# Softmax reciprocals taken in the attention stage, and a closing stage that divides from PSUM

### Which function is being tuned?

```python
b, s, d = x.shape
qkv = jnp.einsum('bsd,ed->bse', x, qkv_w) + qkv_b
...
scores = jnp.einsum('bhqe,bhke->bhqk', q, k) * scale
attn = jax.nn.softmax(scores, axis=-1)
out = jnp.einsum('bhqk,bhke->bhqe', attn, v)
out = jnp.transpose(out, (0, 2, 1, 3)).reshape(b, s, d)
out = jnp.einsum('bsd,ed->bse', out, proj_w) + proj_b
...
x = _layernorm(x + _L0_attn_ref(x, ...), axis=-1)
```

### Which lines change?

In the attention stage the row of sums in `o_sb` is first gathered by four small DMA transfers into `total` (each head's 512 sums lie on 32 partitions of 16), VectorE takes the reciprocal of 128x16 at turns 11 (of the iteration before, second half) and 15 (of this one, first half), and one DMA transfer stores it to DRAM. The store of the first half is issued ahead of the shift rows and no longer behind them. In the closing stage the loads bring reciprocals, the spread matmul reads them as loaded, VectorE multiplies the features by the spread's PSUM bank, ScalarE normalizes with a scale and an offset, GpSimd keeps the bias and the root, and stores are issued with a lag of four chunks, where it was three.

```diff
 attn_core
+    INVERT_AT = (11, 15)
...
             def store(t, k, qc):
                 sp.wait_ge(o_read, t * 2 + qc + 2)
...
                 for h in range(4):
+                    sp.dma_start(total[qc][32 * h:32 * h + 32], o_sb[qc][32 * h + EA:32 * h + EA + 1]
+                                 .rearrange("j (r f) -> j r f", f=EA)).then_inc(gathered[qc], 16)
+                for h in range(4):
                     sp.dma_start(feats[EA * h:EA * (h + 1)], o_sb[qc][32 * h:32 * h + EA]).then_inc(stored[qc], 16)
-                    sp.dma_start(sums_out.rearrange("b h n -> (b h) n")[bass.ds(t * 4 + h, 1), qc * CH:(qc + 1) * CH],
-                                 o_sb[qc][32 * h + EA:32 * h + EA + 1]).then_inc(stored[qc], 16)
+
+            def store_recip(t, k, qc):
+                sp.wait_ge(recip_done, t * 2 + qc + 1)
+                sp.sem_inc(passed, 1)
+                sp.dma_start(recips_out.rearrange("b g q r f -> (b g) q r f")[bass.ds(t, 1), qc]
+                             .rearrange("x r f -> (x r) f"), recip[qc][:]).then_inc(recip_out[qc], 16)
...
                     store(t - 1, k, 1)
+                store(t, k, 0)
+                if not (static and t == 0):
+                    store_recip(t - 1, k, 1)
                 if not (static and t + 1 >= NI):
                     shift_rows(t + 1, k + p, 1 - p)
-                store(t, k, 0)
+                store_recip(t, k, 0)
...
             def copy_o(t, qc):
                 ve.wait_ge(v_mm, t * TURNS + (qc + 1) * KT + V_CREDIT)
-                ve.wait_ge(stored[qc], t * 128 + 128)
+                ve.wait_ge(stored[qc], t * 64 + 64)
+                if not (isinstance(t, int) and t == 0):
+                    ve.wait_ge(gathered[qc], t * 64)
                 ve.tensor_copy(o_sb[qc][:], o_ps[:]).then_inc(o_read, 1)
+
+            def invert(t, qc):
+                ve.wait_ge(gathered[qc], t * 64 + 64)
+                if not (isinstance(t, int) and t == 0):
+                    ve.wait_ge(recip_out[qc], t * 16)
+                ve.reciprocal(recip[qc][:], total[qc][:]).then_inc(recip_done, 1)
...
+                    if n == 2 * INVERT_AT[0] and not first:
+                        invert(t - 1, 1)
+                    if n == 2 * INVERT_AT[1]:
+                        invert(t, 0)
...
 attn_close
             def load(t, k, p):
-                sp.wait_ge(recip_done, t + 1)
                 sp.wait_ge(hT_done, t * DC + DC)
+                sp.wait_ge(share_mm, t * DC + DC)
                 sp.sem_inc(passed, 1)
-                sp.dma_start(total[p][:], sums[k, :, p * CH:(p + 1) * CH]).then_inc(h_in[p], 16)
+                for g in range(QUADS):
+                    sp.dma_start(recip[p][4 * g:4 * g + 4], recips[k, g, p].rearrange("(h r) f -> h (r f)", h=4)
+                                 ).then_inc(h_in[p], 16)
...
-            pipelined(sp, NC, [(load, 0), (store, 3)])
+            pipelined(sp, NC, [(load, 0), (store, 4)])
...
             def share_out(t, k, p):
-                pe.wait_ge(recip_done, t + 3)
+                pe.wait_ge(h_in[p], k * 80 + 80)
                 for c in range(DC):
-                    pe.wait_ge(share_done, t * DC + c + 1)
+                    pe.wait_ge(hT_done, t * DC + c + 1)
...
-            pipelined(act, NC, [(copy_share, 0)])
+            def norm(t, k, p):
+                act.wait_ge(offset_done, t + 1)
+                act.wait_ge(stored[p], k * 16 + 16)
+                for a in range(TPC):
+                    act.activation(out[p][:, a], res[p][:, a], ACT.Identity, bias=offset[p][:, a:a + 1],
+                                   scale=rstd[p][:, a:a + 1]).then_inc(normed, 1)
+
+            pipelined(act, NC, [(norm, 2)])
...
-            pipelined(pool, NC, [(divide, 0), (add_bias, 0), (root, 1)])
+            pipelined(pool, NC, [(add_bias, 0), (root, 1)])
...
-            def invert(t, k, p):
-                ve.wait_ge(h_in[p], k * 32 + 32)
-                if not (isinstance(t, int) and t < 2):
-                    ve.wait_ge(share_mm, t * DC - DC)
-                ve.reciprocal(recip[p][:], total[p][:]).then_inc(recip_done, 1)
+            def divide(t, k, p):
+                ve.wait_ge(h_in[p], k * 80 + 80)
+                ve.wait_ge(y_mm, t * 2 + 2)
+                for c in range(DC):
+                    ve.wait_ge(share_mm, t * DC + c + 1 + 2 * DC)
+                    ve.tensor_tensor(hT[p][:, c], h[p][:, c], share_ps[p][c][:], ALU.mult).then_inc(hT_done, 1)
...
-            pipelined(ve, NC, [(invert, 0), (add, 1), (moments, 1), (norm, 2)])
+            def offsets(t, k, p):
+                ve.wait_ge(rstd_done, t + 1)
+                ve.scalar_tensor_tensor(offset[p][:], mv[p][:, :, 0], -1.0, rstd[p][:], ALU.mult, ALU.mult
+                                        ).then_inc(offset_done, 1)
+
+            pipelined(ve, NC, [(divide, 0), (add, 1), (moments, 1), (offsets, 2)])
```

More of the change, by code:

```diff
@@ L233, in _, with attn_core @@
             pipelined(dve_, NC, [(rest_parts, 0), (value, 0)])
-def attn_core(nc, parts, values, ident, heads_out, sums_out):
+def attn_core(nc, parts, values, ident, heads_out, recips_out):
     UNITS = 4 * KT
@@ L288, in attn_core @@
         o_sb = [st.sb(f"o_sb{i}", [P, CH]) for i in range(2)]
+        total = [st.sb(f"total{i}", [P, EA]) for i in range(2)]
+        recip = [st.sb(f"recip{i}", [P, EA]) for i in range(2)]
         row_ps = [st.ps(f"row_ps{i}", [P, 2, CH]) for i in range(2)]
@@ L308, in attn_core @@
         stored = [st.sem(f"stored{i}") for i in range(2)]
+        gathered = [st.sem(f"gathered{i}") for i in range(2)]
+        recip_done = st.sem("recip_done")
+        recip_out = [st.sem(f"recip_out{i}") for i in range(2)]
         passed = st.sem("passed")
@@ L369, in _ @@
             store(NI - 1, 0, 1)
+            store_recip(NI - 1, 0, 1)
             for qc in range(2):
-                sp.wait_ge(stored[qc], 128 * NI + 128)
+                sp.wait_ge(stored[qc], 64 * NI + 64)
+                sp.wait_ge(recip_out[qc], 16 * NI)
         @blk.tensor
@@ L477, in _ @@
                 pool.memset(k2[p][ROWS:K2], 1.0).then_inc(ones_set, 1)
-                pool.sem_inc(stored[p], 128)
+                pool.sem_inc(stored[p], 64)
         @blk.vector
@@ L538, in _, with attn_close @@
             copy_o(NI - 1, 1)
+            invert(NI - 1, 1)
 EPS = 1e-5
-def attn_close(nc, x, heads, sums, proj_wT, proj_b_row, ident, x1):
+def attn_close(nc, x, heads, recips, proj_wT, proj_b_row, ident, x1):
     with Stage(nc, "cl") as st:
@@ L553, in attn_close @@
         h = [st.sb(f"h{i}", [P, DC, CH]) for i in range(2)]
-        total = [st.sb(f"total{i}", [HA, CH]) for i in range(2)]
         recip = [st.sb(f"recip{i}", [HA, CH]) for i in range(2)]
-        share = [st.sb(f"share{i}", [P, DC, CH]) for i in range(2)]
         xr = [st.sb(f"xr{i}", [P, TPC, D]) for i in range(2)]
@@ L565, in attn_close @@
         rstd = [st.sb(f"rstd{i}", [P, TPC]) for i in range(2)]
+        offset = [st.sb(f"offset{i}", [P, TPC]) for i in range(2)]
         share_ps = [[st.ps(f"share_ps{i}{c}", [P, CH]) for c in range(DC)] for i in range(2)]
@@ L573, in attn_close @@
         spread_done = st.sem("spread_done")
-        recip_done = st.sem("recip_done")
         share_mm = st.sem("share_mm")
-        share_done = st.sem("share_done")
         hT_done = st.sem("hT_done")
@@ L582, in attn_close @@
         rstd_done = st.sem("rstd_done")
+        offset_done = st.sem("offset_done")
         normed = st.sem("normed")
@@ L622, in _ @@
             pe.sem_inc(y_mm, 4)
+            pe.sem_inc(share_mm, 2 * DC)
             pe.wait_ge(const_in, 48)
@@ L646, in _ @@
         def _(act):
[L647 to L653, removed]
-            pipelined(act, NC, [(copy_share, 0)])
+            act.sem_inc(normed, 2 * TPC)
+            def norm(t, k, p):
[5 more added lines that the diff above has]
+            pipelined(act, NC, [(norm, 2)])
         @blk.gpsimd
@@ L659, in _ @@
             pool.sem_inc(xb_done, 2)
-            pool.sem_inc(hT_done, 2 * DC)
             for p in range(2):
@@ L666, in _ @@
             pool.wait_ge(const_in, 48)
[L668 to L673, removed]
             def add_bias(t, k, p):
@@ L689, in _ @@
             ve.sem_inc(added, 4)
-            ve.sem_inc(normed, 2 * TPC)
-            ve.sem_inc(recip_done, 2)
+            ve.sem_inc(hT_done, 2 * DC)
             ve.wait_ge(const_in, 48)
@@ L720, in moments @@
                 ve.tensor_scalar(var[p][:], mv[p][:, :, 1], EPS, None, ALU.add).then_inc(dve, 1)
-            def norm(t, k, p):
+            def offsets(t, k, p):
                 ve.wait_ge(rstd_done, t + 1)
[L724 to L727, removed]
-            pipelined(ve, NC, [(invert, 0), (add, 1), (moments, 1), (norm, 2)])
+                ve.scalar_tensor_tensor(offset[p][:], mv[p][:, :, 0], -1.0, rstd[p][:], ALU.mult, ALU.mult
+                                        ).then_inc(offset_done, 1)
```

(7 more changed lines are left out.)

### What did one profiled run look like?

How to read it: one execution, slowest core, us unless ns; L and a number is a source line. 1 busy time by engine, 2 the same in 40 slices (tenths; PEclk the granted TensorE clock), 3 DMA queues, 4 the chain that set the end, 5 groups by cost and what they waited for, 6 DMA issues and landing times. The chain is left out here.

```text
span 6521.5 us, 122596 instructions
## 1 busy us (share of the span) xinstructions
PE 5833.2 (89%) x33868; PEld 3321.9 (51%) x33868; DVE 4089.2 (63%) x9905; ACT 2995.0 (46%) x6773; POOL 1822.1 (28%) x1778
## 2 busy tenths in 40 slices
PE   8799999999954999998999799999899898888677
PEld 4222222222222566666555466666455465666566
DVE  6788888888634666665222466666333233888787
ACT  2177777777710566665111366666211122222266
POOL 2100000000023566665111366666221100222155
PEclk9799999999966999999999899999899998999888
DMA  7656555565423000001111101001212155323332
GB/s 226 144 80 89 76 88 82 81 89 74 65 81 104 26 30 29 29 29 52 52 48 35 43 29 31 29 29 31 84 55 63 43 184 186 83 83 83 89 97 81
DMA packets 517552, 477.87 MB, mean 73 GB/s; under 512 B 65308, under 2 KB 435792, under 8 KB 515408
## 3 DMA queue, kind: packets, MB, share of 16 engines
q1 hardware_dynamic: 517456, 476.74, 31.1%
HBM read 315.74 MB, written 160.01 MB: 73 GB/s over the span
## 5 line engine op out<-in xcount | busy, mean ns | idle before, releaser
L491 DVE TENSOR_REDUCE co_neg_max<-co_row_ps 128x1 f32<-128x1024 f32 x1024 | 1217.0, 1220 | 265.9 <-PE co_row_ps L387 262.7
L460 ACT ACTIVATE co_probs<-co_col_ps 128x512 f32<-128x512 f32 x2048 | 1117.6, 597 | 420.4 <-PE co_col_ps L404 394.0
L404 PE MATMUL co_col_ps<-co_q,co_k 99*128 99x512 bf16 x2048 | 706.7, 382 | 9.4 <-ACT co_probs L460 6.6
L387 PE MATMUL co_row_ps<-co_k,co_q 96*128 96x512 bf16 x2048 | 632.7, 391 | 33.5 <-DMA co_k<-qk_parts 26.7
L1067 POOL TENSOR_TENSOR wa_probs<-wa_probs,wa_recip 128x512 f32<-128x512 f32 x512 | 522.2, 1041 | 465.9 <-DVE wa_recip L1108 465.9
L1096 DVE CUSTOM_DVE_ANT_0 wa_sim<-wa_s_ps,wa_mask 128x256 f32<-128x256 f32 x1024 | 376.7, 415 | 403.0 <-PE wa_s_ps L927 383.1
L988 ACT ACTIVATE wa_probs<-wa_sim,wa_low 128x256 f32<-128x256 f32 x1024 | 510.9, 501 | 193.3 <-DVE wa_low L1096 193.3
L413 PE MATMUL co_o_ps<-co_probs,co_v 128*32 128x512 f32 x4096 | 545.7, 605 | 57.6 <-DVE co_o_sb L514 54.2
L404 PEld LDWEIGHTS co_col_ps<-co_q,co_k 99*128 99x128 bf16 x2048 | 195.3, 96 | 656.5 <-ACT co_probs L460 431.3
L1341 ACT ACTIVATE gf_ge<-gf_g_ps,gf_bias 128x512 f32<-128x512 f32 x192 | 131.8, 687 | 824.3 <-PE gf_g_ps L1315 824.3
L896 PE MATMUL wa_qk_ps<-wa_w,wa_hT 128*128 128x512 f32 x1024 | 483.5, 616 | 1.0 <-ACT wa_hT L977 1.0
(11 more groups left out here) (216 smaller groups left out, 10086.8 us busy)
## 6 DMA issues: line engine op xcount, KB each, us to landing
co_q<-qk_parts SPq DMA_DIRECT2D x384, 128.0 KB, 8.7
co_k<-qk_parts SPq DMA_DIRECT2D x384, 128.0 KB, 11.3
qk_parts<-pj_split SPq DMA_DIRECT2D x96, 256.0 KB, 2.8
rec<-tp_recs SPq DMA_DIRECT2D x16, 1028.0 KB, 7.0
ts_rc<-rec SPq DMA_DIRECT2D x64, 257.0 KB, 2.7
values<-pj_v SPq DMA_DIRECT2D x64, 256.0 KB, 3.6
co_v<-values SPq DMA_DIRECT2D x32, 512.0 KB, 13.6
wa_xr<-x SPq DMA_DIRECT2D x128, 128.0 KB, 2.0
```

What stands on the lines that cost most here:

```text
L387: mm = pe.matmul(row_ps[u % 2][:, half], q1[p][0:ROWS, h, qt * P:(qt + 1) * P], k1[p][0:ROWS, h, half * CH:(half + 1) * CH], start=True, s ...
L404: pe.matmul(col_ps[pos % 3][:], k2[p][0:K2, h, kt * P:(kt + 1) * P], q2[p][0:K2, h, qc * CH:(qc + 1) * CH], start=True, stop=True).then_in ...
L460: act.activation(probs[m % 4][:, h], col_ps[place(m, h) % 3][:], ACT.Exp, scale=float(EA) ** -0.5).then_inc(col_read, 1)
L491: ve.tensor_reduce(neg_max[p][:, u:u + 1], row_ps[u % 2][:].rearrange("r a n -> r (a n)"), AXX, ALU.max, negate=True).then_inc(maxed, 1)
```

### How fast was the old version?

| what | value |
| --- | --- |
| time, median of 3 (lowest to highest) | 6516.03 us (6512.47 to 6516.5) |
| the profiled execution: own time, span | 6523.31 us, 6521.5 us |
| copies of `o_ps` in the attention stage, first to last | 324.4 to 1818.7 us |
| first `cl_total` load, last `cl_out` tile | 1826.0 us, 2098.2 us |
| TensorE, VectorE, ScalarE, GpSimd busy, whole span | 89%, 63%, 46%, 28% |
| granted TensorE clock, 1000 to 1400 us, and 1930 to 2080 us | 1.00, 0.69 |
| DMA, 1888 to 2100 us: share busy, mean rate | 30.4%, 91 GB/s |
| DMA in a chunk of the closing stage | `cl_h`, `cl_xr` and the store of `cl_out`, 512 KB each, `cl_total` 32 KB |
| median issue to landing there: `cl_h`, `cl_xr`, `cl_total` | 4.6, 5.3, 2.1 us |

### Faster or slower?

The kernel now needs 2.2% less time.

| what | before | after |
| --- | --- | --- |
| time, median (lowest to highest) | 6516.26 us (6512.47 to 6520.4) | 6373.33 us (6371.46 to 6373.86) |
| span of the profiled execution | 6521.5 us | 6370.9 us |
| attention stage, first to last copy of `o_ps` | 324.4 to 1818.7 = 1494.3 us | 318.2 to 1812.2 = 1494.0 us |
| last copy of `o_ps` to last `cl_out` tile | 279.5 us | 128.9 us |
| one chunk of the closing stage | 17.19 us | 6.40 us |

The ratio after to before is 0.978, 95% interval 0.9763 to 0.9797: 143 us less, between 132 and 154 us. The two profiled spans differ by 150.6 us, and 279.5 - 128.9 = 150.6 us lies between the last copy of `o_ps` and the last `cl_out` tile. What comes ahead of the first copy was 6.2 us shorter, and that is scatter: the first copy starts at 316.5 to 325.3 us in the eight kernels of this document, without regard to the change.

The account below looks back on a forecast made before the run. The prediction took a ring of waits to bound the closing stage at 17.07 us a chunk, falling to 6.8 us once cut. 6516 - 154 + 3 (attention stage) = 6365 us, range 6338 to 6408 us.

Parts of the forecast that it names:

- a ring: Closing stage: inversion, spread, projection, then VectorE's add, moments and norm each wait in turn, 17.07 us a chunk, no engine busy.
- its upper level: Closing stage: a TensorE that never waits runs near its faster clock, about 5.4 us a chunk against 9.7 us.
- 6.8 us: Closing stage: time taken for one chunk after the change, against 17.07 us before.
- some 12 us: Closing stage: loads asked two chunks ahead, about 7 us to landing, then spread and product; half is 6 us.
- The saving of 154 us: Closing stage: 15 x (17.07 - 6.8) us saved.
- the sum: Whole kernel: 6516 - 154 us for the closing stage + 3 us for the attention stage = 6365 us.
- the range's upper end of 6408 us: Whole kernel: the slow end of the range, with TensorE left at its slow pace.
- The change cuts the ring: Closing stage: reciprocals by DMA let spread follow projection; product goes to VectorE, norm to ScalarE; 6.8 us a chunk.
- A charge of 3 us: Attention stage: cost charged for the added reciprocals and gathers, most of 13 us being hidden.
- 13 us of reciprocals: Attention stage: 64 reciprocals of an estimated 0.2 us on VectorE, busy 330 of 400 us, so most hides.
- The way to the other side: Attention stage: late gathers cost 6 us in each of 32 iterations, 192 against 154 us, about 6554 us; slower 0.03.
- The feared late gathers: Attention stage: gathers land late behind operand loads; VectorE stalls at key tile 11 and TensorE with it, 6 us an iteration.

### Why was the prediction right, and what it had missed?

**Main cause.** The kernel became 143 us faster, and the gain lies in the closing stage, which went from 279.5 to 128.9 us. That stage was a ring: VectorE inverted the softmax sums of a chunk (3.33 us), only then TensorE spread them and projected the chunk before, only then VectorE added, took moments and normalized, and came to the next inversion. The change opens it by loading reciprocals that the attention stage has taken, and it also issues the stores one chunk later (a lag of four for three). With the reciprocals alone (loads in place of the inversion, all else of the closing stage as before) the kernel took 6422 us, 94 us under the 6516 of before; with that and the store lag of four it took 6375.9 us, and the whole change 6373.3 us. The reciprocals and the lag together are thus 140 of the 143 us.

**The ring, more than the work.** With nothing taken away, only TensorE's projection of the last chunk put ahead of the spread of this one, so that the inversion runs beside it, the kernel took 6434.0 us, 82 us less. So more than half of the gain is to be had from the order alone. The work is not free either: in that kernel VectorE, which still inverted, was busy 142 of 150 us and held the chunk at 10.94 us.

**The clock.** The prediction took TensorE to come back to its upper level once it never waits for long, and to need 5.4 us a chunk. It did: granted clock 0.66 before and 0.94 after, spread and projection 9.7 us and then mostly 5.7 us, overlapping so that chunks without a wait come every 5.56 us.

**The chunk.** The forecast was 6.8 us, as half of some 12 us from a load's issue to the product, against 17.07 us. Measured were 6.40 and 17.19 us. The saving of 154 us came out as 150.6 us in the profiled spans: 13 x (17.19 - 6.40) = 140 us between the third and the sixteenth chunk, 10 us at the stage's two ends. The size was right, in part by luck: the 12 us round trip for two chunks is not what held the stage. What did was TensorE's 5.56 us and waits for loads, and how long those are was set by a part of the change that the sum left out.

**What it missed: the store lag had no term in the sum.** The prediction asked how far ahead loads are requested and found two chunks; it did not see that a load also stands behind a store in the sync engine's list, and that the store waits for its norm. This loop of about 20 us closes over three chunks with a lag of four and over two with three. With the lag alone put back to three the changed kernel took 6433.1 us, 60 us more. Had the change left the lag alone, the same sum would have been 68 us off, with the time above the range's upper end of 6408 us. The lag by itself in the kernel before did nothing (6515.6 us), as the loads landed there well ahead of an inversion that waited for VectorE anyway.

**Moves counted that are worth nothing.** "The change cuts the ring" was credited to the loaded reciprocals and to the moves together: the product from GpSimd to VectorE, the norm to ScalarE, the copy dropped. Without the moves the kernel took 6375.9 us against 6373.3 us. With the moves and the lag but the inversion kept in the closing stage it took 6510.8 us. Both say that they are off the path: they shift busy time between engines (GpSimd 76 of 85 us without them, 43 with them) of which none ends last.

**The attention stage.** A charge of 3 us was made for it, with 13 us of reciprocals that would mostly hide. It was 1494.0 us against 1494.3 us long; 64 reciprocals of 0.24 us (estimated at 0.2) all hid in VectorE's waits for TensorE. At the stage's end a chain of gather, reciprocal and store is added: from the last copy to the first load of the closing stage it was 7.3 us before and 9.8 us after. These 2.5 us are already in the 128.9 us.

**The 8 us that were missed.** The forecast was 6365 us and the time 6373.3 us. The closing stage gave 150.6 us in the profiles, as much as the sum has net (154 - 3 = 151), and yet the kernel gained only 143 us: some 8 us are lost outside of it. They come with the reciprocals that the attention stage takes and the closing stage loads; no run separates the two. The median time less the time from the last copy of the attention output to the last normalized tile is 6236 to 6239 us in the four kernels that store sums and 6244 to 6247 us in the four that store reciprocals. The profiles have the loss behind the closing stage, in stages whose code is the same: 4420.2 to 4423.3 us from the last `cl_out` tile to the end in the first four, 4429.0 to 4433.6 us in the others. The sum had no such term, and no run here shows its cause.

**The way to the other side.** The feared late gathers exist: their landing took 1.7 us in the median and up to 15.8 us behind operand loads. But VectorE waited for a gather three times in the stage, 10.1 us in all, and 7.2 us of that were the last two, when nothing is left to stall. Ten key tiles of lead were enough.

**What holds the chunk at 6.40 us, and what stays open.** The 83.23 us from the third spread to the sixteenth are, nearly all, TensorE's: 13 x 5.56 = 72.3 us that it takes when nothing waits, 5.6 us in five waits for loads, and 5.0 us because three projections, each right behind a spread that had waited, took 5.3 to 5.4 us and not 3.72. So TensorE ends last, delayed by loads. In the stretch that was read, the loads stood behind a store: norm, store, loads and spread took 19.2 us for three chunks, where TensorE alone would need 16.7 us. Whether a longer lag takes these waits away was not tried. An estimate of what is left to gain is the difference of 83.2 and 72.3 us, 11 us.

### What carries over to other kernels?

Where every engine of a stage is far from busy, draw the ring of waits and count over how many items it closes; an operation's cost is what it adds to that ring, and reordering two calls can be worth more than removing one. Then look for the next ring behind it, above all through the list that issues DMA: a store that waits for a late result holds back the loads behind it, and one item more of lag was worth nothing before the first ring was open and 60 us after. Last, subtract the stage's gain from the kernel's: what is missing, 8 us here, was paid somewhere else. Moves between engines that are on no ring can be left out.

### What did the runs show of the hardware?

VectorE's norm of 128x256 (a `tensor_scalar` from SBUF to SBUF) took 408 ns, but up to 2433 ns, 1196 ns in the mean of 50, in the kernel where it fell together with GpSimd's products and bias. In the four norms of one chunk two were stretched, by 1.0 and 2.0 us, beside a product of 1.26 us and the bias, which itself grew from 2.34 to 2.39 us only. Where reciprocals were loaded and the norms stayed on VectorE, they fell beside GpSimd's tiny root operation instead and took at most 0.42 us. The Trainium skill ("SBUF — State Buffer", "SBUF: two separate sides") states that VectorE and GpSimd share a port pair by an exclusive lock, held for a whole instruction, for VectorE instructions of some modes; this trace agrees in that VectorE's norms were stretched by up to 2.0 us beside an instruction of 2.39 us, while GpSimd's was hardly longer; that the norm is of such a mode no run shows. ScalarE's norm of the same size in the changed kernel took 583 to 602 ns and was never stretched, beside the same bias.

A reciprocal's time went by its columns more than by its elements: 8192 sums took 3.33 us as 16x512, and 2048 sums took 0.24 us as 128x16, a fourteenth of the time for a quarter of the elements and a thirty-second of the columns. At that rate the 8192 sums of a chunk cost 4 x 0.24 = 0.97 us once they lie on all 128 partitions.
